# A ring that grows inside each hop, three more chunks turned by blocks through DRAM, and later splits in hop 0

**Profile.** How to read it: one execution, slowest core, us unless ns; L and a number is a source line. 1 busy time by engine, 2 the same in 40 slices (tenths; PEclk the granted TensorE clock), 3 DMA queues, 4 the chain that set the end, 5 groups by cost and what they waited for, 6 DMA issues and landing times.

```text
span 248.4 us, 3724 instructions
## 1 busy us (share of the span) xinstructions
PE 242.4 (98%) x1118; PEld 202.1 (81%) x1118; DVE 202.2 (81%) x385; ACT 191.6 (77%) x337; POOL 15.9 (6%) x25
## 2 busy tenths in 40 slices
PE   8999999999999999999999999999999999999992
PEld 8888888888888888888888888888888888888881
DVE  0797999796878989897897878786886879888945
ACT  2898998887769878879778777867677798678752
POOL 1000000000003030311000000000000000011322
PEclk9999999999999999999999999999999999999998
DMA  7999999940000000000033121200340300304012
GB/s 234 362 396 383 386 387 387 393 184 0 0 3 1 1 0 3 0 0 0 1 112 63 43 42 54 33 0 1 72 90 11 84 0 3 78 16 119 0 47 82
DMA packets 31556, 25.28 MB, mean 102 GB/s; under 512 B 20400, under 2 KB 21296, under 8 KB 31408
## 3 DMA queue, kind: packets, MB, share of 16 engines
q1 hardware_dynamic: 31248, 24.72, 30.6%
q10 hardware_dynamic: 288, 0.33, 0.4%
HBM read 21.63 MB, written 3.41 MB: 101 GB/s over the span
## 4 chain that ended last, share of the span: by engine, by line
PE 97%; DVE 1%; POOL 0%; issue 0%; DVEq 0%; POOLq 0%
PE filters L519 19%; PE filters L520 19%; PE filters L529 19%; PE pair L519 10%; PE pair L529 10%; PE pair L520 10%; PE weighted L494 2%; PE filters L558 1%; PE pair L465 1%; PE turned L496 1%; PE turned L465 0%; PE weighted L465 0%; PE filters L554 0%; PE weighted L548 0%; PE weighted L542 0%; PE weighted L543 0%
## 5 line engine op out<-in xcount | busy, mean ns | idle before, releaser
L854 DVE TENSOR_TENSOR ring_low<-adj,ring_high 128x512 fp32r<-128x512 f32 x221 | 146.3, 686 | 27.1 <-ACT ring_high L722 25.4
L722 ACT ACTIVATE ring_high<-adj 128x512 fp32r<-128x512 f32 x221 | 136.1, 629 | 29.4 <-PE filters L520 10.8
L519 PE MATMUL filters<-ring_high,operand_low 128*128 128x512 f32 x137 | 54.5, 398 | 0.0
L529 PE MATMUL filters<-ring_low,operand_high 128*128 128x512 f32 x137 | 53.5, 390 | 0.0
L520 PE MATMUL filters<-ring_high,operand_high 128*128 128x512 f32 x137 | 53.3, 389 | 0.0
L519 PE MATMUL pair<-ring_high,operand_low 128*128 128x512 f32 x84 | 32.8, 391 | 0.0
L529 PE MATMUL pair<-ring_low,operand_high 128*128 128x512 f32 x84 | 32.7, 390 | 0.0
L520 PE MATMUL pair<-ring_high,operand_high 128*128 128x512 f32 x84 | 32.7, 389 | 0.0
L529 PEld LDWEIGHTS filters<-ring_low,operand_high 128*128 128x128 f32 x137 | 25.7, 188 | 5.6 <-DVE ring_low L854 0.2
L520 PEld LDWEIGHTS filters<-ring_high,operand_high 128*128 128x128 f32 x137 | 25.8, 188 | 5.3 <-issue 0.2
L519 PEld LDWEIGHTS filters<-ring_high,operand_low 128*128 128x128 f32 x137 | 25.7, 188 | 5.3 <-issue 0.2
(11 more groups left out here) (112 smaller groups left out, 265.7 us busy)
## 6 DMA issues: line engine op xcount, KB each, us to landing
adj<-a_t SPq DMA_DIRECT2D x48, 256.0 KB, 9.6
resident_raw<-a_t SPq DMA_DIRECT2D x16, 256.0 KB, 9.8
scratch<-turned_blocks SPq DMA_DIRECT2D x9, 256.0 KB, 2.0
turned_rows<-scratch SPq DMA_DIRECT2D x36, 64.0 KB, 2.7
nodes<-x_rows SPq DMA_DIRECT2D x1, 1024.0 KB, 11.8
lead<-lead_in SPq DMA_DIRECT2D x3, 256.0 KB, 3.4
out_rows<-nodes SPq DMA_DIRECT2D x3, 256.0 KB, 2.5
lead<-lead_in ACTq DMA_DIRECT2D x1, 192.0 KB, 3.0
```

The lines of the kernel that those rows point to most:

```text
L519: nc.tensor.matmul(bank, y_low, a_high, start=first, stop=False)
L529: used = nc.tensor.matmul(bank, y_high, a_low, start=False, stop=last)
L722: nc.scalar.activation(high_slot(n), source, ACT.Copy).then_inc(high_ready, 1)
L854: nc.vector.tensor_tensor(low_slot(n), source, high_slot(n).bitcast(F32), ALU.subtract).then_inc(low_ready, 1)
```

**Timings so far.**

| what | value |
|---|---|
| median of 3 runs | 250.26 us (250.04 to 251.08) |
| the profiled execution's own time | 250.16 us |
| its span | 248.4 us |
| PE (TensorE matmul) busy | 242.4 us (98%) |
| DVE (VectorE) busy | 202.2 us (81%) |
| ACT (ScalarE) busy | 191.6 us (77%) |
| share of PE in the chain of waits that ended last | 97% |
| granted TensorE clock, mean | 0.995 |

**Reference program.**

```python
def _L0_gnn_ref(x, A, W1, b1, W2, b2):
    h = relu(A @ (x @ W1) + b1)
    return relu(A @ (h @ W2) + b2)

def _L1_gnn_ref(x, A, W1, W2, W3):
    A2 = A @ A
    A3 = A2 @ A
    return (A @ x @ W1 + A2 @ x @ W2 + A3 @ x @ W3) / 3.0

x = layernorm(x + _L0_gnn_ref(x, adj, W1, b1, W2, b2))
x = layernorm(x + _L1_gnn_ref(x, adj, V1, V2, V3))
```

**Patch.**

- The three (hop, chunk) pairs (1, 0), (1, 1), (1, 2) join `BY_BLOCKS`: their turn is made by VectorE and DMAs, and comes 14, 13 and 13 steps after the chunk's end instead of 4. Chunk (1, 3) is still turned by TensorE, 8 steps after its end instead of 4. The layernorms of chunks 1 to 3 of hop 1 take the plan `LATE`.
- In every hop from its ninth step on the ring may use the operand blocks of chunks 1 to 3 that the hop will write but hasn't yet, until the chunk ends. `PLACES` and `USED_BEFORE` take the place of `slot_of` and `used_before`.
- In hop 0 the posts of odd chunks write to the PSUM bank `turned`, those of even ones to `weighted`, and the splits of chunks 0, 1, 2 come 14, 4 and 2 items later.
- `adj` is aligned to 2048 bytes in SBUF, the small buffers lie ahead of it; `par` holds one weight at a time, the second being loaded after hop 0's posts; the biases have a buffer of their own. The warm-up matmuls read a constant zero tile instead of one that VectorE clears.
- The wide item of hop 2's chunk 0 comes one step later, that of chunk 2 three steps later.

```diff
...
 ACT = mybir.ActivationFunctionType
-W2, B1, B2 = 0, D, D + 1
-V3 = B2 + 1
-PARAMS = V3 + D
+BANK = 2048
+W2, V3 = 0, D
+BIASES = V3 + D
+PARAMS = BIASES + 2
 BLOCK = 32
 STRIPS = P // BLOCK
-BY_BLOCKS = {(2, 0): 17, (2, 1): 18, (2, 2): 16, (2, 3): 17, (3, 0): 20, (3, 1): 20, (3, 2): 19, (4, 0): 14, (4, 1): 13}
-POSTS_AFTER = BY_BLOCKS
+BY_BLOCKS = {(1, 0): 14, (1, 1): 13, (1, 2): 13, (2, 0): 17, (2, 1): 18, (2, 2): 16, (2, 3): 17, (3, 0): 20, (3, 1): 20, (3, 2): 19, (4, 0): 14, (4, 1): 13}
+POSTS_AFTER = {(1, 3): 8, **BY_BLOCKS}
+LATE_CHUNKS = (1, 2, 3,)
+SPLIT_LATER = {(0, 0): 14, (0, 1): 4, (0, 2): 2}
 def streamed(k):
...
          3: [(0, range(0, 12)), (1, range(0, 12)), (0, range(12, 16)), (1, range(12, 16)), (2, ALL), (3, ALL)]}
-WIDE_AFTER = {(2, 0): 9, (2, 1): 11, (3, 0): 4}
+WIDE_AFTER = {(2, 0): 10, (2, 1): 11, (2, 2): 8, (3, 0): 4}
 def tile_order(hop):
...
-SPARE = HOPS - 1
-SPARE_SLOTS = CHUNKS - 1
+SPARE_FROM = 8
 BEFORE = [0]
...
 ITEMS = BEFORE[-1]
-DEEP_FROM = BEFORE[STEPS.index((SPARE, 0, 8))] + RING
-def used_before(n):
-    if n < DEEP_FROM:
-        return n - RING
-    return max(n - RING - SPARE_SLOTS, DEEP_FROM - RING - 1)
-def slot_of(n):
-    if n < DEEP_FROM:
-        return n % RING
-    turn = (n - DEEP_FROM) % (RING + SPARE_SLOTS)
-    return RING + turn if turn < SPARE_SLOTS else (DEEP_FROM + turn - SPARE_SLOTS) % RING
+OVERHANG = 12
+def spare_places():
+    opened, closed = {}, {}
+    for hop in range(HOPS):
+        for c in range(1, CHUNKS):
+            opened[hop, c] = BEFORE[STEPS.index(tile_order(hop)[SPARE_FROM])] - 1
+            closed[hop, c] = BEFORE[end_of(hop, c)] if hop < HOPS - 1 else ITEMS
+    return opened, closed
+def ring_places():
+    free, closed = spare_places()
+    free.update({slot: slot - RING for slot in range(RING)})
+    places, before = [], []
+    for n in range(ITEMS + OVERHANG + 3 * RING):
+        place = min((p for p in free if n < closed.get(p, n + 1)), key=free.get)
+        places.append(place)
+        before.append(free[place])
+        free[place] = n
+    return places, before
+PLACES, USED_BEFORE = ring_places()
+def first_spare(n):
+    place = PLACES[n]
+    return place not in range(RING) and all(p in range(RING) or p[0] != place[0] for p in PLACES[:n])
 def room_after(items):
-    return next(n for n in range(items + RING, items + RING + SPARE_SLOTS + 1) if used_before(n) >= items)
+    return next(n for n, before in enumerate(USED_BEFORE) if before >= items)
 CLOSE = {"stats": (1, 3), "moments": (2, 4), "shift": (4, 6), "apply": (5, 6, 7, 8), "high": 9, "low": 10}
 WIDELY = {"stats": (2, 6), "moments": (4, 8), "shift": (6, 10), "apply": (7, 8, 11, 12), "high": 13, "low": 15}
-OVERHANG = 12
 LIFT_STEP = (1, 2, 0)
...
 def norm_plan(hop, c):
-    return LATE if (hop, c) == (1, 3) else CLOSE if hop == HOPS - 1 else WIDELY
+    return LATE if hop == 1 and c in LATE_CHUNKS else CLOSE if hop == HOPS - 1 else WIDELY
 def norms(n, part, at=None):
...
             if (hop, c) != (HOPS - 1, CHUNKS - 1) and room_after(BEFORE[post_step(hop, c)]) + later == n]
+def splits(n, later):
+    return [(hop, c) for hop in (0, 2, 3) for c in range(CHUNKS)
+            if room_after(BEFORE[post_step(hop, c)]) + SPLIT_LATER.get((hop, c), 0) + later == n]
 def graph_layers(nc: bass.Bass, a_t, lead_in, x_rows, params, lifts, scratch, out_rows):
...
         half_columns = TPC // HALVES * P
+        ident = sb("ident", [P, P])
+        stats = sb("stats", [P, TPC, STATS])
+        moments = sb("moments", [P, TPC, 2])
+        exponent = sb("exponent", [P, TPC])
+        rstd = sb("rstd", [P, TPC])
+        shift = sb("shift", [P, TPC])
+        bias = sb("bias", [P, 2])
+        place[0] = (place[0] + BANK - 1) // BANK * BANK
         adj = sb("adj", [P, CHUNKS, BLOCKS, CHUNK])
...
         chunk_t = sb("chunk_t", [P, CHUNK])
-        par = sb("par", [P, PARAMS])
+        par = sb("par", [P, D])
         lift_high = sb("lift_high", [P, THIRD + 1, D], F32R)
         lift_low = sb("lift_low", [P, THIRD + 1, D], F32R)
-        ident = sb("ident", [P, P])
-        stats = sb("stats", [P, TPC, STATS])
-        moments = sb("moments", [P, TPC, 2])
-        exponent = sb("exponent", [P, TPC])
-        rstd = sb("rstd", [P, TPC])
-        shift = sb("shift", [P, TPC])
         filters = psum("filters", [P, CHUNKS, CHUNK])
...
         layer_1_in = sem("layer_1_in")
-        warm_ready = sem("warm_ready")
         ident_zero = sem("ident_zero")
...
         def slot(ring, operand, n):
-            if slot_of(n) < RING:
-                return ring[:, slot_of(n), :]
-            c = slot_of(n) - RING + 1
-            return operand[:, (SPARE + 1) % 2, c * TPC:(c + 1) * TPC, :].rearrange("p t d -> p (t d)")
+            if PLACES[n] in range(RING):
+                return ring[:, PLACES[n], :]
+            hop, c = PLACES[n]
+            return operand[:, (hop + 1) % 2, c * TPC:(c + 1) * TPC, :].rearrange("p t d -> p (t d)")
         def turned_place(tensor, hop, c):
...
             return sum(not streamed(tile) for _, _, tile in order[:order.index((0, c, k)) + 1])
+        def weighted_bank(hop, c):
+            return turned if hop == 0 and c % 2 else weighted
         def product_of(g):
...
                 if n == 20:
-                    sp.dma_start(par[:, W2:V3], params[:, W2:V3]).then_inc(layer_0_in, 16)
+                    sp.dma_start(par[:], params[:, W2:V3]).then_inc(layer_0_in, 16)
+                    sp.dma_start(bias[:], params[:, BIASES:]).then_inc(layer_0_in, 16)
                 if n >= IN_FLIGHT:
...
             sp.dma_start(lift_raw[:], lifts[:]).then_inc(lifts_in, 16)
-            sp.dma_start(par[:, V3:], params[:, V3:]).then_inc(layer_1_in, 16)
+            sp.wait_ge(post_multiplied, CHUNKS)
+            sp.dma_start(par[:], params[:, V3:BIASES]).then_inc(layer_1_in, 16)
             def store_blocks(hop, c):
...
                     sp.dma_start(rows, strip).then_inc(rows_in[n], 16)
+            for c in range(3):
+                store_blocks(1, c)
+                load_rows(1, c)
             store_blocks(2, 0)
...
                     pe.wait_ge(operand_low_ready, len(X_GROUPS))
-                elif hop == 0 and c > 0:
-                    pe.wait_ge(operand_low_ready, operands(hop, c - 1))
+                elif hop == 0 and c > 1:
+                    pe.wait_ge(operand_low_ready, operands(hop, c - 2))
+                elif hop == 1 and c == 0:
+                    pe.wait_ge(operand_low_ready, operands(0, CHUNKS - 1))
                 elif hop == 1 and c > 0:
...
                 elif (hop, c) == (0, 0):
-                    pe.wait_ge(layer_0_in, 16)
+                    pe.wait_ge(layer_0_in, 32)
                 bank_free(hop, c)
                     if hop in (0, 3):
-                        w = V3 if hop else W2
-                        last = nc.tensor.matmul(weighted[:, t, :], tile, par[:, w:w + D], start=True, stop=True)
+                        last = nc.tensor.matmul(weighted_bank(hop, c)[:, t, :], tile, par[:], start=True, stop=True)
                     else:
...
             def warm():
-                nc.tensor.matmul(filters[:, 1, 0:P], chunk_t[:, 0:P], chunk_t[:, 0:P], start=True, stop=True)
+                nc.tensor.matmul(filters[:, 1, 0:P], zeros, zeros, start=True, stop=True)
             def half_products(k, half):
...
                 return nc.tensor.matmul(last_banks[t], source, ident[:], is_transpose=True, start=False, stop=last)
-            pe.wait_ge(warm_ready, 1)
+            zeros = nc.const_aps.tensor(0.0, (P, P), F32)
             for _ in range(WARM):
...
                     if (hop, c) == (0, 0):
-                        act.wait_ge(layer_0_in, 16)
-                    b = B2 if hop else B1
-                    nc.scalar.activation(chunk_t[:], sums_of(hop, c), ACT.Relu, bias=par[:, b:b + 1]
+                        act.wait_ge(layer_0_in, 32)
+                    nc.scalar.activation(chunk_t[:], sums_of(hop, c), ACT.Relu, bias=bias[:, hop:hop + 1]
                                          ).then_inc(chunk_evacuated, 1)
...
                     act.wait_ge(post_multiplied, visited(hop, c))
-                    source = turned[:] if hop == 2 else weighted[:]
+                    source = turned[:] if hop == 2 else weighted_bank(hop, c)[:]
                 nc.scalar.activation(operand_high[:, (hop + 1) % 2, part, :], source, ACT.Copy
...
                     evacuate(hop, c)
-                for hop, c in posts(n, 0):
-                    if hop in (0, 2, 3):
-                        operand_tiles(hop, c)
+                for hop, c in splits(n, 0):
+                    operand_tiles(hop, c)
                 for t in range(TPC):
...
                     visits(n)
-                    if n == DEEP_FROM:
-                        act.wait_ge(chunk_summed, SPARE * CHUNKS)
+                    if hop and first_spare(n):
+                        act.wait_ge(chunk_summed, PLACES[n][0] * CHUNKS)
```

(26 more changed lines are left out.)

**After the run.** New time over old: 1.0286, so slower.

The changed kernel takes 257.74 us (median of 4 runs, 255.50 to 258.34) against 250.26 us (250.04 to 251.08): a ratio of 1.0286, with a 95% interval of 1.0262 to 1.0310, or 7.5 us slower. The profiled execution took 257.18 us, its span is 255.4 us.

What follows compares the result with a forecast made beforehand. The prediction took TensorE to bound the kernel wherever the change acts, busy all 15.00 us in both hop 1 windows. Its sum was 250.26 - 1.35 - 0.3 + 0.2 = 248.8 us, with a range of 247.7 to 250.6 us.

Steps and rivals of the forecast that it cites:

- a post by transposes at 0.45 us: TensorE, hop 1: each post by transposes costs it 0.45 us; three go, taking off 1.35 us, while chunk 3's only moves.
- 0.3 us for waits for a low part: The grown ring takes back TensorE's waits for a low part, two seen of 0.16 and 0.15 us: 0.3 us off.
- 0.2 us of waiting: Hop 1's last operand, finished four steps later, nears its first read in hop 2; VectorE has less slack: 0.2 us added.
- VectorE at about 94% of hop 1: VectorE, 89% busy in hop 1, gains some 0.7 us per window, reaching about 94%, still under TensorE.
- The three turns: Added on VectorE: three turns by blocks of 703 ns each, 2.1 us in all.
- The way named as the strongest to the other side: VectorE falls behind in hop 1 and early hop 2; TensorE waits 2.8 us: 251.5 us; slower by over 0.5%: chance 0.08.
- the warm-up, the alignment and hop 0's later splits: Warm-up without VectorE's clearing, alignment, hop 0's later splits: counted as nothing, since TensorE hardly waits there.

**Why the prediction was wrong.**

The main cause: the change puts the work that finishes hop 1's last chunks too late in the programs of ScalarE and VectorE. These two engines do an evacuation, a part of a layernorm or the split of an operand (a "visit") only in front of a fixed ring item, an item being one split tile of `adj`. The operand of the last chunk stood in front of item 113, just where TensorE reads it, and now stands in front of item 119; that of chunk 2 went from two items early to two items late. TensorE stood still for 4.0 and 1.8 us for them in hop 2, and ran the next 3 us at 1.2 instead of 2.4 GHz, for 1.4 us more. A wait of 2.0 us in hop 0, of the same kind, leaves TensorE 1.5 us late there, which is all that hop 1 then gives back. With chunks 0 to 2 turned by TensorE, at the same late places, the kernel still took 258.17 us against 257.74; with both the growth (outside hop 4) and the late posts taken away it took 249.94 us, the time of the kernel before.

Point by point:

- The prediction priced a post by transposes at 0.45 us of TensorE's time and took off three, 1.35 us. Right: between the end of hop 0's first post and the last chunk's transposes in hop 1 the changed kernel makes good 1.5 us, these 1.35 and little else; one wait of 0.23 us for a low part, at 28.4 us of the trace before, is gone too.
- It took off 0.3 us for waits for a low part that the grown ring takes back. Right in kind: of the two small waits in hop 2 one was gone, and with the ring growing only in hop 4 five such waits came, 1.8 us together. But the prediction took the ring's growth to be a gain alone. That is the first of the two steps that failed. A visit's item is the first whose slot is free only after TensorE's chosen step; when the ring widens from four slots to seven, that item is up to three further on, for the same step. In hop 0 it moved the first evacuation from in front of item 15 to item 18, ScalarE did it at 23.69 instead of 21.61 us, and TensorE waited 2.04 us. The growth alone, with hop 1's posts as before, made the kernel 251.59 us, 1.65 us more than without it.
- It put back 0.2 us of waiting, because the last operand of hop 1 is finished four steps later, close to the step that first reads it. This is the second step that failed: the place was right, the size wrong by twenty times (4.04 us), and the wait of 1.82 us for chunk 2's operand and the fall of the clock had no term. Before, the residual sum of the last chunk began 1.9 us after its transposes (104.09 to 106.01), now 5.4 us (106.80 to 112.21). That is 3.5 us more, on top of the 2.7 us of the four later steps; with the ring growing in hop 4 only and the same late post it is 2.3 us (105.99 to 108.27), so 3.1 of the 3.5 us come with the growth's three items. From the sum to the operand it is 10.8 us before and 10.9 now. So the operand came 6.3 us later (123.14 against 116.83) in a place that had no items to spare. The prediction looked at how far the steps lay apart and didn't count the items, which the program's lists give: six too late. Posted six steps after the end instead of eight, before the ring grows, the last chunk made TensorE wait 0.35 us, and the kernel took 254.38 us.
- It put VectorE at about 94% of hop 1, still under TensorE. It was under TensorE, and less busy than that: 25.60 us of 30, since part of its work had moved out of these windows. The three turns took 0.705 us each as foreseen and aren't the main cause. The way named as the strongest to the other side was a VectorE that falls behind by its load, 251.5 us; the time did go the other way, but for another reason and much further, by 7.5 us instead of 1.2.
- It counted the warm-up, the alignment and hop 0's later splits as nothing. Right, 249.94 us for them and the other small parts alone; the first products start 0.9 us earlier and all but 0.05 us of it is waited away by the first post.

The two parts are worse together than apart: the late posts with their turns by blocks cost 2.9 us (252.80 against 249.94), the growth 1.65 us, both 7.8 us (257.74 against 249.94), 3.3 us more than the sum. The late place of the last chunk's post falls behind the opening of hop 2's spare slots, the early one doesn't. What remains open is the last microsecond. The item count gave 1.3 us for the wait of the last chunk posted at six steps and 0.35 were measured (that TensorE's wait of 1.95 us for chunk 2, just before, lets VectorE run ahead is argued, not shown). Without the turns on VectorE chunk 2's wait was 1.0 us shorter and the last chunk's 0.4 us longer.

That an engine doesn't do a visit before the items in front of it is seen in the order of VectorE's and ScalarE's rows: in the changed kernel the evacuation of hop 0's first chunk, at 23.69 us, comes behind three more ring items than before. The page "TensorE: Matmul & The Clock Gate" of the Trainium skill (section "Architectural detail: the array is 16× 32×32, not 1× 128×128") calls the queues of ScalarE and VectorE strict FIFO, which agrees.

**What to carry to other kernels.**

Where side work is pinned to item numbers of a ring, a deeper ring is also a later schedule: count for each result the item it is made at and the item it is read at, and look at the difference before and after. A lead of some items is to be had only from an engine with time to run ahead; VectorE, 85 to 89% busy in hop 1, didn't have it. Moving work off a saturated engine gains its small price only if the results that feed the engine keep their place.

**What was not expected of the hardware.**

A wait of TensorE can cost more than itself. After the wait of 4.04 us the granted clock was at 1.2 GHz for seven load distances (1.4 us more), and after one of 4.40 us, with the three chunks turned by TensorE at the same places, it fell as well (loads 0.43 us apart); after those of 1.82, 2.04, 2.54 and 1.95 us in the traces above the distances stayed at 0.23 us. The spread of the runs goes with the clock: the changed kernel took 255.50 us in the run whose mean granted clock was 0.996, and 257.18, 258.29 and 258.34 us at 0.990, 0.991 and 0.986. With the growth in hop 4 only, the runs at 0.998 and 0.996 took 251.89 and 252.26 us, those at 0.990 and 0.991 took 253.34 and 253.53: 1.4 us apart, the price of one such fall. With the last chunk posted at six steps the runs at 0.994 and 0.995 took 253.29 and 253.86 us, those at 0.991 and 0.990 took 255.30 and 254.89. Which wait drew the fall in the runs without a trace, or whether one did, wasn't seen.
